# Graph network with mixing: a wait added inside each set of five gathers

**Profile.** The page is one execution under the profiler, slowest core; times in us unless marked ns, Lnnn a source line. Parts: engine busy times, 40 slices in busy tenths (PEclk is TensorE's granted clock), DMA queues, the critical chain, the costliest instruction groups (busy, mean ns, idle before and its releaser), DMA issues. The chain is left out here.

```text
span 2857.6 us, 47883 instructions
## 1 busy us (share of the span) xinstructions
PE 2542.7 (89%) x16831; PEld 2360.9 (83%) x16831; DVE 1694.1 (59%) x4350; ACT 1328.9 (47%) x2855; POOL 1181.0 (41%) x1326
## 2 busy tenths in 40 slices
PE   6888999899989998988987999449899999999998
PEld 6778998899889988985666888448898899998898
DVE  4666877687768776555667232355456554444665
ACT  3334665466546654554522222222245454554687
POOL 1323553355335433556730322466654455554100
PEclk9989999999999999999975999757788999999899
DMA  4211112111211121233214444333221233333011
GB/s 108 69 35 38 41 46 63 38 43 45 62 38 45 45 60 30 53 79 91 85 52 127 149 145 145 108 106 90 86 82 37 73 102 89 89 97 93 12 46 30
DMA packets 137166, 205.25 MB, mean 72 GB/s; under 512 B 35134, under 2 KB 98430, under 8 KB 136803
## 3 DMA queue, kind: packets, MB, share of 16 engines
q1 hardware_dynamic: 99842, 107.97, 12.6%
q0 software_dynamic: 37088, 94.23, 12.4%
HBM read 168.50 MB, written 33.62 MB: 71 GB/s over the span
## 5 line engine op out<-in xcount | busy, mean ns | idle before, releaser
L924 POOL DMA_INDIRECT gat<-table,srcT x400 | 408.4, 1021 | 369.5 <-DVE m L2642 243.0
L1068 POOL DMA_INDIRECT x_rows<-table,srcT x392 | 383.6, 979 | 288.8 <-PE pg L1836 130.6
L588 PE MATMUL pa<-w,act 128*125 128x256 f32 x2400 | 360.7, 289 | 15.2 <-DVE act L2401 13.5
L588 PE MATMUL pb<-hT,w 128*128 128x378 f32 (+1 forms) x1920 | 338.0, 312 | 8.9 <-ACT gf L1907 7.8
L588 PEld LDWEIGHTS pa<-w,act 128*125 128x125 f32 x2400 | 315.9, 188 | 19.8 <-DVE act L2401 17.9
L2156 ACT ACTIVATE gf<-pb,bne 128x378 f32<-128x378 f32 (+1 forms) x320 | 194.1, 607 | 240.7 <-PE pb L588 147.8
L588 PEld LDWEIGHTS pb<-hT,w 128*128 128x128 f32 x1920 | 287.8, 190 | 12.6 <-ACT gf L1907 7.3
L1907 ACT ACTIVATE gf<-pb,b1s 128x378 f32<-128x378 f32 (+1 forms) x320 | 165.7, 518 | 119.3 <-PE pb L588 82.0
L2401 DVE TENSOR_TENSOR act<-gf,act 128x378 fp32r<-128x378 f32 (+1 forms) x320 | 154.3, 484 | 99.0 <-ACT act L1910 67.5
L588 PE MATMUL pb<-act,fw 128*128 128x378 f32 (+1 forms) x960 | 170.7, 328 | 25.3 <-ACT gf L2156 22.2
L3383 DVE TENSOR_TENSOR act<-gf,act 128x378 fp32r<-128x378 f32 (+1 forms) x180 | 87.6, 487 | 150.6 <-ACT act L2160 138.7
(11 more groups left out here) (492 smaller groups left out, 5713.5 us busy)
## 6 DMA issues: line engine op xcount, KB each, us to landing
e<-in_L_ffn_W_dram SPq DMA_DIRECT2D x40, 512.0 KB, 4.4
spill<-m SPq DMA_DIRECT2D x80, 170.0 KB
msg<-spill SPq DMA_DIRECT2D x40, 340.0 KB, 2.9
yslots<-yo SPq DMA_DIRECT2D x64, 128.0 KB
fraw<-in_L_ffn_W_dram SPq DMA_DIRECT2D x32, 256.0 KB
w1r<-in_L_mix_W_dram SPq DMA_DIRECT2D x7, 1024.0 KB, 4.9
gat<-table,srcT POOLq DMA_INDIRECT x400
x_rows<-table,srcT POOLq DMA_INDIRECT x392
```

What stands on the lines that cost most here:

```text
L588: mm = nc.tensor.matmul(ps, lhs(l), rhs(r), start=first and n == 0, stop=last and n == 2)
L924: pool.indirect_dma_start(out=gat[:, i % 2, c, :], out_offset=None, in_=table0, in_offset=bass.IndirectOffsetOnAxis(ap=srcT[:, i * GC + c: ...
L1068: pool.indirect_dma_start(out=x_rows[:, n % UB, c, :], out_offset=None, in_=table1, in_offset=bass.IndirectOffsetOnAxis(ap=srcT[:, at:at + ...
```

**Timings so far.**

| what | before |
|---|---|
| time, median of 3 (lowest to highest) | 2852.56 us (2849.97 to 2854.14) |
| the profiled execution: time, span | 2859.36 us, 2857.6 us |
| TensorE matmul busy, over the span | 2542.7 us (89%) |
| VectorE, ScalarE, GpSimd busy, over the span | 59%, 47%, 41% |
| gathers into `gat` (L924) | 400 in 408.4 us, from 83.7 to 1268.5 us |
| one gather, minimum, median, maximum | 938, 944, 2185 ns |
| TensorE busy from 280 to 500 us | 208.98 of 220 us |

**Computes.**

```python
h_fwd = h @ W_forward.T
h_rev = h @ W_reverse.T
messages = h_fwd[src] * direction[:, 0:1] + h_rev[src] * direction[:, 1:2]
scores = jnp.einsum('ef,hf->eh', messages, attn_forward[0])
scores = jax.nn.leaky_relu(scores, negative_slope=0.2)
```

```python
for i in range(DEPTH):                       # 4
    h = _layernorm(x, ln1_g[i], ln1_b[i])
    x = x + _linear_attn(h, Wq[i], Wk[i], Wv[i], Wo[i], bo[i])
    h = _layernorm(x, ln2_g[i], ln2_b[i])
    x = x + (gelu(h @ W1[i] + b1[i]) @ W2[i] + b2[i])
```

**Patch.** Inside `fetch`, before the fourth gather of each set, GpSimd waits until the first three gathers of that set have landed. The constant counts the earlier sets of that buffer and three more landings. Gathers, their order, the buffers and every other engine's program stay.

```diff
             for c in range(GC):
+                if c == 3:
+                    pool.wait_ge(s[f"gat{i % 2}"], 16 * GC * (i // 2) + 16 * 3)
                 pool.indirect_dma_start(out=gat[:, i % 2, c, :], out_offset=None, in_=table0,
                                         in_offset=bass.IndirectOffsetOnAxis(ap=srcT[:, i * GC + c:i * GC + c + 1], axis=0)
                                         ).then_inc(s[f"gat{i % 2}"], 16)
```

**Estimate beforehand.** TensorE was taken to set the pace during the gathers, busy 208.98 of 220 us. The opening's 3 us plus 6 x 1 us made 9 us at most; with some recovered, 6.5 us, hence 2859 us, range 2851 to 2870 us.

**Outcome.** The edit cost 0.55% of the run time.

The changed kernel takes 2871.52 us (median of 11 runs, 2859.25 to 2881.16) against 2855.44 us for the kernel before (median of 11 runs, 2848.3 to 2862.64). The ratio is 1.0055, with a 95% interval of 1.0037 to 1.0073, so the change costs about 0.0055 x 2855 = 16 us. The profiled executions have spans of 2870.0 and 2857.6 us.

What follows compares the result with a forecast made beforehand.

Steps and rivals of the forecast that it cites:

- A set takes 1.5 to 2.3 us longer: In each of 80 sets GpSimd's added landing wait replaces a 0.30 us gap, 120 to 185 us in all.
- Nearly all of it is off the path: Of the 120 to 185 us, little delays the kernel: messages read sets two later, most roots wait for VectorE with GpSimd idle.
- Only the roots of the opening and of the first groups of three layers can reach the end: Only roots starting right behind a set can delay the end; the nine later groups cost nothing; 9 us at most.
- 3 us in the opening: Two sets stand ahead of the second group's root; two waits of 1.5 us make it about 3 us later.
- six times 1 us at the first groups of three layers: In three layers the first two groups lack slack: six delays of about 2 us, half counted for other queued work.
- The sum: Opening plus first groups of three layers: 3 + 6 x 1 = 9 us at most, some recovered, so 6.5 us.
- The way to the other side: Fewer gathers in flight shorten issues of up to 2185 ns and free DMA queues; near 2846 us, faster 0.12.

**Why the prediction was wrong.**

The prediction said slower, 2859 us, with 2851 to 2870 us as the range. The kernel is slower, but the loss was put in the wrong layers and at less than half its size: 6.5 us in place of about 16 us, and the measured median lies above the range.

The main cause is that GpSimd, in the last of the four mixing layers, needs more time for a set of five gathers than VectorE's messages leave it (a message is what VectorE makes of a set, and it frees the set's buffer). A set there waits for a landing twice, inside (mostly 1.8 to 2.1 us) and ahead of the next set (about 2.4 us), and so takes 10.1 us or more, where the messages before the change came one in 9.6 us ahead of the first late root and one in 9.8 us on average. In the first three layers they came one in 14.9 us on average. With the added wait in the 17 sets of that layer alone the loss is 0.50% (0.31 to 0.68%); in the 63 others alone it is 0.05% (-0.13 to 0.23%). With the added wait in all sets, but without the older landing wait in the last layer, the kernel takes 0.26% less than before (0.05 to 0.47%).

Point by point:

- **A set takes 1.5 to 2.3 us longer.** This was right for most sets: the idle time ahead of the fourth gather is 1.8 to 1.9 us in most of the rows of the last layer, with 0.30 us there before. All of GpSimd's landing waits grew from 28.9 to 214.0 us. The Trainium skill, "DMA: Bandwidth & Descriptors", in its section "Anatomy of one DMA", gives about 2.0 us of fixed cost for a DMA issued by GpSimd. The trace is near it: counted from the end of a gather's issue, GpSimd's landing waits in the last layer are 1.8 to 2.6 us, but for one of 3.8 us.
- **Nearly all of it is off the path, since messages read a set two sets later and GpSimd has idle time.** This is the step that failed. Two sets of lead help against a delay that comes once; against a set that is slower than the message, the lead is used up set by set. The idle time was taken over the whole stage, and most of it lay in the first three layers: 483 us there, 87 us in the last. In the last layer of the kernel before, six of the 17 sets already started on the landing of the set ahead, at best 8.5 us behind it, against one message in 9.6 us.
- **Only the roots of the opening and of the first groups of three layers can reach the end.** The last layer was left out; it makes no roots for a layer behind it. But its own roots (of the second layernorm, `h_rs` and `h_nr`) stand behind the sets too, and once the queue is late they are late by a whole set: the input `h_ve` of one was ready at 1179.24 us, and the root ran at 1187.25 us. So the late queue showed in two places: in ScalarE's waits of 6.31 and 7.87 us for late roots, and in VectorE's waits of 3.68 and 6.64 us for the last two sets. When the roots were put ahead of the set in two groups, ScalarE's waits for roots fell from 15.8 to 1.6 us between 1137 and 1290 us, VectorE's for gathers rose from 10.3 to 26.2 us, and the kernel was no faster (0.98% over before, 0.70 to 1.27%). GpSimd then waited 4.8 us for the roots' inputs, so this does not tell what the late roots cost by themselves.
- **3 us in the opening, and six times 1 us at the first groups of three layers.** The delays came: in the opening ScalarE's `hk` of the second group began 4.0 us later and TensorE transposed it 2.25 us later, and near 317 us, where ScalarE waited 5.01 us for the root, two messages that were 6.2 us apart came 11.95 us apart. But they were given back. The first message of the last layer is 1.0 us later, and with the wait in the opening and these layers alone the time rose by 0.05% (-0.13 to 0.23%, so 6.6 us at most). The sum took each delay as final, with half of it off in the layers, and followed none to the end of the stage.
- **The way to the other side: with fewer gathers in flight, issues get shorter and the roots earlier.** It did not come: the gathers' issues take 409.7 us in place of 408.4 us, 2020 ns at most in place of 2185 ns.

**What to carry to other kernels.**

Before a wait is put into a loop of an engine that seems to have time, compare the time of one turn with the pace of its consumer, stage by stage, and take the tightest stage. Slack in buffers pays for a delay that comes once, not for a turn that is longer than the pace. Two waits for landings in one turn add up, so where one is added, the other should be looked at: here the new wait added 0.55%, and leaving the older one out in the last layer, with the new one kept, ended 0.26% under the kernel before. The Trainium skill, "DMA: Bandwidth & Descriptors", says under "Rules for kernel authors" to issue a DMA early and wait on its semaphore late, so that the fixed cost overlaps with work. The runs agree: with the added wait kept and the wait for the set before left out, the last layer fell from 196.4 to 176.0 us.

**What had not been expected.**

TensorE's granted clock was higher where an early delay was given back, and lower where the late ones arose. The stretches between the same messages in the trace after (us, busy time and instructions of each engine, granted clock, DMA share, GB/s):

```profile
141.79:167.44 25.65, 22.40 (x160) 21.18 (x159) 19.16 (x42) 8.11 (x14) 7.19 (x10) 0.93 0.20 62
167.44:188.56 21.12, 19.65 (x145) 18.78 (x145) 16.12 (x28) 6.15 (x13) 6.12 (x7) 0.92 0.10 26
...
1182.70:1225.49 42.79, 37.69 (x273) 37.14 (x272) 24.02 (x62) 20.55 (x43) 21.23 (x24) 0.92 0.19 49
1225.49:1265.31 39.82, 33.17 (x233) 32.73 (x232) 17.15 (x42) 19.32 (x40) 20.19 (x23) 0.87 0.21 52
```

In the first two the same 160 and 145 matmuls took 27.26 and 24.23 us before, at a granted clock of 0.81 and 0.79; so 4.7 us came back there, at the higher clock. In the last two it was the other way: 39.14 and 31.72 us before, at 0.96 and 1.00. Behind TensorE's 4.60 us of standing, nine matmuls took 2.12 us, and the nine ahead of it 1.23 us. The granted clock just ahead of the stall, just behind it, and over the stretches of the two jumps at the late roots:

```profile
1184.71 1.23 PE L588 MATMUL pa<-w,act 128*125 128x256 f32 x9
...
1191.98 2.12 PE L588 MATMUL pa<-w,act 128*125 128x256 f32 x9
...
1184.00:1186.00 2.00, 1.93 (x17) 1.72 (x15) 0.35 (x2) 0.00 (x0) 0.94 (x1) 1.00 0.28 100
1190.54:1195.40 4.86, 4.86 (x23) 4.86 (x24) 3.17 (x7) 3.02 (x7) 2.54 (x3) 0.50 0.21 46
...
1182.70:1199.34 16.64, 12.04 (x78) 11.83 (x77) 5.80 (x14) 7.16 (x16) 9.39 (x12) 0.79 0.19 48
1225.49:1243.75 18.26, 12.10 (x78) 11.89 (x77) 5.04 (x14) 7.16 (x16) 10.40 (x13) 0.72 0.19 45
```

So the clock was at the upper of its two levels, 2.4 GHz, ahead of the stall, and at the lower, 1.2 GHz, for at least 4.86 us behind it. Between the messages at the two late roots the clock was 1.00 before, and TensorE was busy for 9.12 us with 71 matmuls and 9.34 us with 75. Scaled to the 78 of the trace after, I estimate that 2.0 and 2.4 us of the two jumps are the lower clock behind the stall, and not the stall itself. Why the clock was higher in the early stretch was not tried.

The other surprise is that leaving out the older landing wait in the last layer, with the added wait kept, beats the kernel before, 2842.73 us against 2850.39 us. The kernel before with that wait left out was not run.
